# Gated cross-attention: x added onto gate*mem by accumulating DMAs in three of four row tiles

## The edit

For units 0 to 5 (row tiles 0 to 2) the product gate*mem is written into `row`, and a DMA on GpSimd's queue adds the unit's 128x512 of x onto it, 256 KB each; ScalarE's square waits for the DMA. x of row tile 3 is loaded and added as before. The scaling of row tile 2 moves from ahead of unit 6's product to behind the last unit's sum of squares, and VectorE's first product waits for group F6, the last reader of `row`'s addresses.

```diff
--- before.py
+++ after.py
@@ -85,6 +85,8 @@
                  for u, ((_, start, stop, _), kb) in enumerate(zip(UNITS, GATE_AT))]
         LAST = len(UNITS) - 1
 
+        BY_DMA = 6
+
         GATE_ORDER = ["F0", "F2", "F4", "F6", "F1", "F3", "F5", "F7", "G0", "G1", "F8", "G2", "G3", "G4", "G5", "G6",
                       "G7", "G8"]
 
@@ -107,7 +109,7 @@
         wt0_in = [sem(f"wt0_{h}_in") for h in range(2)]
         a_in = [sem(f"a{q}_in") for q in range(4)]
         g1_in, g2_in = [sem(f"g1{i}_in") for i in range(4)], [sem(f"g2{i}_in") for i in range(4)]
-        row_in = [sem(f"row{n}_in") for n in range(NT)]
+        row_in = sem("row_in")
         bias_in, norm_in = sem("bias_in"), sem("norm_in")
         ones_done, const_done = sem("ones_done"), sem("const_done")
         ct_high, ct_low, wt0_high, wt_high, wt_low = (sem("ct_high"), sem("ct_low"), sem("wt0_high"), sem("wt_high"),
@@ -123,7 +125,7 @@
         mem_mm, mem_even_copied, mem_odd_copied = sem("mem_mm"), sem("mem_even_copied"), sem("mem_odd_copied")
         memt_mm, memt_high, memt_low = sem("memt_mm"), sem("memt_high"), sem("memt_low")
         gate_mm, pre_done, sig_done, gm_done = sem("gate_mm"), sem("pre_done"), sem("sig_done"), sem("gm_done")
-        added, sq_done, guarded_done, rstd_done = sem("added"), sem("sq_done"), sem("guarded_done"), sem("rstd_done")
+        x_added, added, sq_done, guarded_done, rstd_done = [sem(f"x_added{u}") for u in range(BY_DMA)], sem("added"), sem("sq_done"), sem("guarded_done"), sem("rstd_done")
         weighted, scaled, first_scaled = sem("weighted"), sem("scaled"), sem("first_scaled")
         out_done, last_done = sem("out_done"), sem("last_done")
 
@@ -162,8 +164,7 @@
                          ).then_inc(norm_in, DMA)
 
             sp.wait_ge(gate_mm, gate_done("F6"))
-            for n in range(NT):
-                sp.dma_start(row[:, n, :], x[n]).then_inc(row_in[n], DMA)
+            sp.dma_start(row[:, NT - 1, :], x[NT - 1]).then_inc(row_in, DMA)
             for n in range(NT - 1):
                 sp.wait_ge(scaled, n + 1)
                 sp.dma_start(out[:, n, :], row[:, n, :]).then_inc(out_done, DMA)
@@ -197,6 +198,11 @@
                     pool.tensor_tensor(rstd[:, one], guarded[:, one], minus_half, ALU.pow).then_inc(rstd_done, 1)
 
             for u in range(LAST + 1):
+                if u < BY_DMA:
+                    n, start, stop, _ = UNITS[u]
+                    pool.wait_ge(gm_done, u + 1)
+                    pool.dma_start(row[:, n, start:stop], x[n, :, start:stop], accum_op=ALU.add
+                                   ).then_inc(x_added[u], DMA)
                 mean(u)
 
         @block.scalar
@@ -296,7 +302,10 @@
 
             def square(u):
                 n, start, stop, _ = UNITS[u]
-                act.wait_ge(added, u + 1)
+                if u < BY_DMA:
+                    act.wait_ge(x_added[u], DMA)
+                else:
+                    act.wait_ge(added, u + 1 - BY_DMA)
                 nc.scalar.activation(gates[u][:, :], row[:, n, start:stop], ACT.Square, scale=SCALE,
                                      accum_out=part[:, u:u + 1]).then_inc(sq_done, 1)
 
@@ -435,13 +444,16 @@
             def gate_mem(u):
                 n, start, stop, _ = UNITS[u]
                 dve.wait_ge(sig_done, u + 1)
-                nc.vector.tensor_tensor(gates[u][:, :], gates[u][:, :], mem[:, n, start:stop], ALU.mult
-                                        ).then_inc(gm_done, 1)
+                if u == 0:
+
+                    dve.wait_ge(gate_mm, gate_done("F6"))
+                to = row[:, n, start:stop] if u < BY_DMA else gates[u][:, :]
+                nc.vector.tensor_tensor(to, gates[u][:, :], mem[:, n, start:stop], ALU.mult).then_inc(gm_done, 1)
 
             def add_x(u):
                 n, start, stop, _ = UNITS[u]
                 dve.wait_ge(gm_done, u + 1)
-                dve.wait_ge(row_in[n], DMA)
+                dve.wait_ge(row_in, DMA)
                 nc.vector.tensor_tensor(row[:, n, start:stop], gates[u][:, :], row[:, n, start:stop], ALU.add
                                         ).then_inc(added, 1)
 
@@ -454,10 +466,9 @@
                 pre(u)
                 if u in (2, 4):
                     scale(u // 2 - 1, 0)
-                elif u == 6:
-                    scale(2, 0)
                 gate_mem(u)
-                add_x(u)
+                if u >= BY_DMA:
+                    add_x(u)
                 if u == 0:
                     dve.wait_ge(norm_in, DMA)
 
@@ -473,11 +484,12 @@
             add_x(LAST)
 
             _, start, stop, _ = UNITS[LAST]
-            dve.wait_ge(added, LAST + 1)
+            dve.wait_ge(added, LAST + 1 - BY_DMA)
             dve.wait_ge(guarded_done, LAST)
             nc.vector.tensor_tensor_reduce(gates[LAST][:, :], row[:, n, start:stop], row[:, n, start:stop],
                                            1.0 / float(D), guarded[:, n:n + 1], ALU.mult, ALU.add,
                                            part[:, LAST:LAST + 1]).then_inc(last_done, 1)
+            scale(2, 0)
             scale(n, BANK)
 
         @block.tensor
```

## What the kernel has to compute

```python
memory_proj = einsum('bme,de->bmd', memory, W_mem)
scores = einsum('bnd,bmd->bnm', x, memory_proj) / sqrt(D)          # D = 1024
mem = einsum('bnm,bmd->bnd', softmax(scores), memory_proj)
gate = sigmoid(einsum('bnf,df->bnd', concat([x, mem]), W_gate) + b_gate)
fused = x + gate * mem
out = fused * rsqrt(mean(fused**2, axis=-1) + 1e-6) * norm_w
```

## Baseline

| | us |
|---|---|
| median of 3 runs (lowest, highest) | 161.25 (160.53, 162.06) |
| the profiled execution, its own time | 160.08 |
| its span on the slowest core (all cores) | 158.3 (155.5 to 158.3) |
| TensorE busy | 142.9 (90%) |
| VectorE busy | 77.3 (49%) |
| ScalarE busy | 57.8 (37%) |
| GpSimd busy | 4.9 (3%) |

### Profiler output for the unedited kernel

One profiled execution on the slowest core, in us unless ns is written; L12 is line 12 of the kernel. 1 busy time (PEld: TensorE's weight loads), 2 busy tenths in 40 slices (PEclk: granted clock), 3 DMA queues, 4 the chain that ended last, 5 costly groups with the idle time before them and its releaser, 6 DMA issues.

```text
span 158.3 us, 1802 instructions; the slowest of 8 cores (155.5 to 158.3 us)
## 1 busy us (share of the span) xinstructions
PE 142.9 (90%) x744; PEld 122.7 (77%) x744; DVE 77.3 (49%) x95; ACT 57.8 (37%) x83; POOL 4.9 (3%) x19
## 2 busy tenths in 40 slices
PE   0099999999999999999999999999999999999900
PEld 0078888888998998888888888988898888888900
DVE  0196445988329743727197910001350833653661
ACT  3156454589138605124649700001130221313221
POOL 1000000000000000000000000000001001001110
PEclk9999999999999999999999999999999999999985
DMA  4999999999991000300005900000000110300303
GB/s 83 227 300 301 358 319 333 341 258 318 344 348 56 0 0 2 118 19 0 2 0 146 384 4 0 0 0 0 0 4 0 72 60 0 132 0 4 132 0 132
DMA packets 4616, 18.99 MB, mean 120 GB/s; under 512 B 512, under 2 KB 512, under 8 KB 3584
## 3 DMA queue, kind: packets, MB, share of 16 engines
q1 hardware_dynamic: 4320, 18.35, 34.6%
q10 hardware_dynamic: 288, 0.52, 1.9%
HBM read 16.78 MB, written 2.10 MB: 119 GB/s over the span
## 4 chain that ended last, share of the span: by engine, by line
PE 82%; DVE 7%; DMA 4%; ACT 3%; issue 1%; POOLq 0%; POOL 0%; ACTq 0%
PE psum L486 78%; DMA wt_raw<-in_wt 4%; PE psum L548 3%; DVE g_l L320 3%; ACT g_h L205 1%; DVE gate L432 1%; ACT gate L300 1%; DVE gate L438 1%; DVE row L445 1%; PE psum L578 1%; ACT gate L295 1%; DVE row L450 0%; ACT row L312 0%; DVE memt_l L320 0%; DVE row L466 0%
## 5 line engine op out<-in xcount | busy, mean ns | idle before, releaser
L486 PE MATMUL psum<-g_h,a_h 128*128 128x512 f32 (+1 forms) x72 | 26.7, 371 | 0.1
L486 PE MATMUL psum<-g_h,a_l 128*128 128x512 f32 (+1 forms) x72 | 26.4, 366 | 0.0
L486 PE MATMUL psum<-g_l,a_h 128*128 128x512 f32 (+1 forms) x72 | 26.3, 366 | 0.0
L486 PE MATMUL psum<-g_l,memt_h 128*128 128x512 f32 (+1 forms) x72 | 26.3, 366 | 0.0
L486 PE MATMUL psum<-g_h,memt_h 128*128 128x512 f32 (+1 forms) x72 | 26.3, 366 | 0.0
L486 PE MATMUL psum<-g_h,memt_l 128*128 128x512 f32 (+1 forms) x72 | 26.3, 365 | 0.0
L432 DVE TENSOR_TENSOR gate<-psum,bias 128x512 f32<-128x512 f32 (+1 forms) x9 | 5.7, 631 | 35.9 <-PE psum L486 35.9
L320 DVE TENSOR_TENSOR g_l<-g_raw,g_h 128x2048 fp32r<-128x2048 f32 x8 | 18.1, 2287 | 6.1 <-ACT g_h L205 6.1
L486 PE MATMUL psum<-wt_h,ct_h 128*128 128x512 f32 x32 | 13.1, 453 | 7.7 <-DVE wt_h L325 7.7
L295 ACT ACTIVATE gate<-gate 128x512 f32<-128x512 f32 (+1 forms) x9 | 5.3, 584 | 40.2 <-DVE gate L432 40.2
L205 ACT ACTIVATE g_h<-g_raw 128x2048 fp32r<-128x2048 f32 x8 | 15.2, 1925 | 4.5 <-DMA g_raw<-in_g 3.7
(11 more groups left out here) (65 smaller groups left out, 189.8 us busy)
## 6 DMA issues: line engine op xcount, KB each, us to landing
g_raw<-in_g SPq DMA_DIRECT2D x8, 1024.0 KB, 15.5
a_raw<-in_xt SPq DMA_DIRECT2D x4, 512.0 KB, 15.8
row<-in_x SPq DMA_DIRECT2D x4, 512.0 KB, 6.4
wt_raw<-in_wt SPq DMA_DIRECT2D x3, 512.0 KB, 9.8
out<-row SPq DMA_DIRECT2D x3, 512.0 KB, 2.6
ct_raw<-in_ct SPq DMA_DIRECT2D x4, 256.0 KB, 7.3
bias<-in_b_gate SPq DMA_DIRECT2D x1, 512.0 KB, 28.4
norm<-in_norm_w SPq DMA_DIRECT2D x1, 512.0 KB, 3.7
```

Of the source, the lines that this page charges most:

```text
L486: return nc.tensor.matmul(tile, a, m, start=start, stop=stop, skip_group_check=True)
```

## Expected

TensorE was taken to bound the kernel until its last gate group, then a serial VectorE and ScalarE chain. 161.25 + 6.3 (late sigmoid of unit 6) - 0.4 + 0.6 gave about 167.8; predicted 167.5 us, range 162.5 to 174.

## Timing with the edit

The kernel now needs 4.1% more time.

The changed kernel takes 166.7 us (median of 6 runs, 166.46 to 167.21) against 161.08 us for the kernel before (median of 6). The other five runs before are 159.75 to 162.06, with a median of 160.91. The ratio is 1.041, 95% interval 1.038 to 1.044; the quotient of the medians given here, 166.7 and 160.91, is 1.036. Either way the kernel is slower by about 4%. The profiled execution took 167.08 us, with spans of 162.0 to 165.3 us.

The account below looks back on a forecast made before the run.

Parts of the forecast that it names:

- one unit costs 2.1 us plus the trip: Units 0 to 5: sigmoid, product and square at 0.7 us each plus the trip; keeps TensorE's 5.44 us only up to 3.3.
- The form of the sum: From unit 2 to unit 6's sigmoid: 134 us plus four trips, against a start at 145.7; faster only for trips below 2.9.
- its other four terms: Unit 2's bias add, scale and product (0.7, 1.3, 0.7); 2.1 each for units 3 and 5; 0.7 for unit 5's square.
- Two figures that the prediction gave beside its forecast: Total time at other trip lengths: about 173 us for a trip of 5.5 us, 161.3 for about 2.8.
- the tail: End from unit 6's product on: moving row tile 2's scale gains 0.4 us there and loses 0.6 before the last scale.
- The size of the trip: From the product's end to the sums' arrival by GpSimd's DMA: estimated at 4.5 us, making unit 6's sigmoid 6.3 late.
- The rival of the prediction: Units 0 to 5: a trip of about 2.8 us removes the delay, giving 161.3 us; within 1% had chance 0.08.

## Afterwards

### Why the kernel became slower, and where the prediction was right and wrong

The prediction said 167.5 us (162.5 to 174), from 161.25; measured were 166.7 us, from 161.08, a ratio of 1.041 (1.038 to 1.044).

**The main cause** of the slowdown is that the add of x became a round trip of 4.2 us from the end of the product on VectorE over a DMA of GpSimd to ScalarE's square, and that the engines' in-order instruction queues put the next unit's work behind it. With the six accumulating DMAs kept, ScalarE's next sigmoid put ahead of the square that waits, and GpSimd's next DMA (units 1, 3, 5) put ahead of the mean that waits, the kernel took 161.6 us, ratio 1.012, and the sigmoid of unit 6 was back at 36.3 us from the first bias add, where it is in the kernel before; the changed kernel has 41.2. So 4.9 of the 6.0 us that are lost between the first bias add and the end are this order.

**That one unit costs 2.1 us plus the trip, and that this has to stay under the 5.44 us between TensorE's units,** was right. Where no scale stood between, the slowest core took 6.0 and 6.1 us from square to square, with trips of 4.0 and 4.1, so a unit costs 2.0 us plus the trip. It was the order of ScalarE that the prediction named. Lifting that order alone, by putting the next sigmoid ahead of the waiting square, gave 164.5 us (ratio 1.030) and not the 162 expected of it, since GpSimd's order then took its place: a DMA left 3.6 us after its product had ended, behind the mean of the unit before. The prediction's sum didn't need this, as in the changed kernel both orders hold the same trips.

**The form of the sum, 134 us plus four trips against the start of unit 6's sigmoid at 145.7,** was right. With the measured trip of 4.2 us it gives 150.8, and the trace has 41.3 us from the first bias add, which is 150.7 on the time line of the kernel before. So close a fit is in part luck: the unit in which VectorE's scale of row tile 1 waits for the late 1/rms took 3.6 us beyond its trip where the prediction had 3.1, and its other four terms (2.7, 2.1, 2.1 and 0.7) were each 0.1 to 0.2 too large. The sum started afresh at unit 2, and rightly: its sigmoid came at 14.5 us from the first bias add before and after, as idle time had taken up the lag of unit 1 (6.2 before, 7.0 after). The lag behaves alike later: with four units by DMA in place of six the kernel took 160.9 us (ratio 1.007), no more than the moved scale costs alone. Two figures that the prediction gave beside its forecast don't follow from its own sum: a trip of 5.5 us gives 156 for the sigmoid and so about 171.8 us, not 173, and a trip of 2.8 us still has the tail's 0.2, so about 161.5 and not 161.3.

**The size of the trip** was estimated at 4.5 us from a 256 KB store of 2.8 us and a 512 KB load of 3.7 us. It is 4.2 us: 0.3 us until GpSimd issues, and a median of 3.8 from issue to landing. Four trips made the term 1.3 us too large (6.3 against 5.0). With plain DMAs in place of accumulating ones, which leaves gate*mem out of the sums, the trip was 3.7 us, the kernel took 164.3 us, and the lag before unit 6 was 3.2 us. So most of the trip is what a plain load of x on GpSimd's queue has here as well, and the accumulating adds 0.5 us in the mean; whether the same load from another queue would be shorter was not run. The Trainium skill, "DMA: Bandwidth & Descriptors", section "Anatomy of one DMA", puts a DMA issued by GpSimd at about 2.0 us plus bytes over 436e3 per us, which for 262,144 bytes would be an estimate of 2.6 us; the traces have 3.4 us from issue to landing for the plain ones and 3.8 for the accumulating ones, and these decide.

**The step that failed is the tail.** The prediction said that the moved scale of row tile 2 gains 0.4 us ahead of unit 6's product and loses 0.6 ahead of the last scale, so 0.2 us net. Moved alone in the kernel before, it cost 1.3 us (ratio 1.008, 1.005 to 1.011); in the changed kernel the end behind unit 6's sigmoid is 1.2 us longer. The 0.4 gained was right. The 0.6 was 1.0: the prediction let VectorE's scale run beside GpSimd's last power and took only what stands out beyond it, but the power took 1.53 us beside the scale in place of 0.55 alone; it ended after the scale and not beside it. And the 0.7 us of the stores were left out of the sum; the prediction mentioned them and gave no number: on one core the last stores landed 1.1 to 1.2 us later beside the 512 KB store of row tile 2. The trip too large by 1.3 us and the tail too small by 1.0 us nearly cancelled. That the total is closer than its terms is luck.

**The rival of the prediction,** a trip as short as the plain store's 2.8 us, by which nothing would be lost, didn't come about: even plain DMAs from GpSimd's queue had 3.4 us from issue to landing in the median.

One thing stays open: the first bias add came at 110.9 us on the slowest core after and 109.5 before, at means of 108.6 and 108.2 over all cores. It lies ahead of everything that was changed, the cores of one run differ by 3 us or so there, and no run was made for it. The trace shows part of it for that one core: a block of the gate's weights landed at 26.16 us after ScalarE had waited 2.1 us for it, ScalarE's copy for TensorE's next transposes stood behind the work on that block, TensorE was idle for 2.2 us up to 31.72, and its granted clock, 1.00 until then, was 0.50 (the lower level of 1.2 GHz) from 34 to 36 us, while the mean from 25 to 40 us is 0.89 on this core and 1.00 on the seven others. Why that block came late there, and whether the change has any part in it, is not known. The medians of the undisturbed runs are 5.8 us apart, and the ratio of 1.041 makes 6.5 us of 160; the 6.0 us found behind the first bias add lie between.

### What to carry to other kernels

Before an operation of an idle engine is handed to a DMA, write down the round trip (here 4.2 us for a 0.69 us add) and look at every in-order queue that waits for it: what stands behind the wait belongs to the next unit, and here the trip came free once the next unit's work stood ahead of the wait on ScalarE and on GpSimd, while a third wait, VectorE's, was short enough for idle time to take up. A lag that builds up unit by unit cost nothing as long as idle time before the end took it up, so ahead of unit 6 four such DMAs were free where six cost 4.9 us; count from the last ones backwards. Work moved "into a wait" at the end of a kernel isn't free if the engine waited for is slowed by it (1.0 us here), and the 0.7 us behind the last scale speak against sending a large store just ahead of the last ones.

### What the runs showed of the hardware

- GpSimd's power on one element per partition took 0.55 us alone and 1.52 to 1.53 us in every run in which VectorE's scale (1.28 us, with `row` and `norm` as inputs from SBUF) had begun 0.16 us before it; it ended 0.4 us after the scale. Its mean operation (128x1) shows the same: 0.18 us alone, 0.69 beside VectorE's product of `row` and `norm`. The Trainium skill, "SBUF — State Buffer", section "Who interferes with whom", states that a VectorE instruction with two SBUF inputs contends with a GpSimd instruction that reads SBUF, the later one being blocked until the earlier has ended; the traces agree with that, though no run here varied the inputs.
- An accumulating DMA of 128x512 float32 from HBM onto SBUF used 144 packets in place of 80 for the plain one (864 and 480 for six), 0.88 us of GpSimd's issue in place of 0.57, and landed 0.4 us later by the median. The trips of the two units (2 and 4) that had a 512 KB store issued just ahead of them were 4.2 us in place of 3.4 with plain DMAs, and 4.3 in place of 4.1 with accumulating ones.
- Six such DMAs beside TensorE at work left its pace as it was: with both orders changed the sigmoids of units 0 to 6 stood within 0.1 us of those before, counted from the first bias add, on all eight cores.
